# Six-layer decoder kernel: the last cross attention's mask moves from a TensorE product into VectorE's row maximum, and each expert stage runs one block less

**Profiler page.** One profiled execution on the slowest core, in us unless ns is written; L12 is line 12 of the kernel. 1 busy time (PEld: TensorE's weight loads), 2 busy tenths in 40 slices (PEclk: granted clock), 3 DMA queues, 4 the chain that ended last, 5 costly groups with the idle time before them and its releaser, 6 DMA issues. The chain is left out here.

```text
span 4514.9 us, 100102 instructions
## 1 busy us (share of the span) xinstructions
PE 3916.9 (87%) x33128; PEld 3174.9 (70%) x33128; DVE 2713.2 (60%) x7291; ACT 1961.2 (43%) x4070; POOL 2259.9 (50%) x2482
## 2 busy tenths in 40 slices
PE   6998799964889999688969996999999998499991
PEld 5777577643578888677757774767677776399991
DVE  4775566568944443355546663777777775855553
ACT  2554355533223323222224443666666664155550
POOL 2332322123056666565645542676667674256665
PEclk8999899966999999899979997999999998599996
DMA  1000000001279999777710003434443441265653
GB/s 53 1 0 1 30 12 9 3 29 44 94 236 299 300 299 302 236 258 256 257 49 1 0 1 99 107 85 104 104 104 97 96 106 38 88 228 211 226 194 119
DMA packets 294493, 539.05 MB, mean 119 GB/s; under 512 B 37760, under 2 KB 136449, under 8 KB 283265
## 3 DMA queue, kind: packets, MB, share of 16 engines
q1 hardware_dynamic: 153600, 338.81, 22.3%
q0 software_dynamic: 107264, 136.38, 12.1%
q10 hardware_dynamic: 33408, 60.83, 3.5%
HBM read 378.60 MB, written 140.51 MB: 115 GB/s over the span
## 5 line engine op out<-in xcount | busy, mean ns | idle before, releaser
L2049 POOL DMA_INDIRECT L_ffn_xin<-zs,L_ffn_listed x464 | 501.0, 1080 | 298.6 <-issue 165.0
L562 POOL TENSOR_TENSOR L_xattn_p<-L_xattn_p,L_xattn_rsum 128x1024 f32<-128x1024 f32 x256 | 484.2, 1891 | 222.9 <-DVE L_xattn_rsum L664 219.5
L2409 POOL DMA_INDIRECT L_ffn_back<-ys,L_ffn_slots x320 | 310.9, 971 | 203.8 <-DVE x_res L2426 85.3
L2081 PE MATMUL L_ffn_bank<-L_ffn_xT,L_ffn_w 128*128 128x256 f32 x1536 | 367.4, 383 | 4.9 <-ACT L_ffn_xT L2148 3.1
L599 DVE TENSOR_REDUCE L_xattn_negmax<-L_xattn_scores 128x2 f32<-128x1024 f32 x256 | 310.4, 1212 | 80.4 <-PE L_xattn_scores L771 80.4
L1305 ACT ACTIVATE L_attn_pT<-L_attn_bank 128x384 f32<-128x384 f32 x512 | 223.3, 488 | 296.5 <-PE L_attn_bank L1411 157.1
L698 ACT ACTIVATE L_xattn_p<-L_xattn_scores,L_xattn_negmax 128x512 f32<-128x512 f32 x512 | 346.4, 687 | 5.3 <-DVE L_xattn_negmax L599 4.5
L2148 ACT ACTIVATE L_ffn_xT<-L_ffn_bank 128x512 f32<-128x512 f32 (+1 forms) x232 | 137.8, 594 | 409.2 <-DVE L_ffn_yo L2307 193.9
L2081 PEld LDWEIGHTS L_ffn_bank<-L_ffn_xT,L_ffn_w 128*128 128x128 f32 x1536 | 279.0, 192 | 38.7 <-issue 5.1
L783 PE MATMUL L_xattn_turned<-ident,L_xattn_p 128*128 128x128 f32 x2048 | 270.0, 275 | 27.7 <-POOL L_xattn_p L562 27.7
L2300 DVE TENSOR_TENSOR L_ffn_hid<-L_ffn_sg,L_ffn_bank 128x256 f32<-128x256 f32 x192 | 80.9, 422 | 328.5 <-issue 189.9
(11 more groups left out here) (385 smaller groups left out, 11435.0 us busy)
## 6 DMA issues: line engine op xcount, KB each, us to landing
L_ffn_w<-in_L_ffn_w SPq DMA_DIRECT2D x80, 1024.0 KB
L_ffn_w<-in_L_ffn_w SPq DMA_DIRECT2D x192, 384.0 KB
ys<-L_ffn_yo ACTq DMA_DIRECT2D x232, 256.0 KB
kv<-kv_v_row SPq DMA_DIRECT2D x128, 256.0 KB
L_xattn_mask<-in_L_xattn_mask POOLq DMA_DIRECT2D x256, 128.0 KB, 2.5
L_xattn_k_raw<-kv SPq DMA_DIRECT2D x128, 256.0 KB, 2.6
L_xattn_v<-kv SPq DMA_DIRECT2D x16, 2048.0 KB, 9.5
kv<-kv_k_row SPq DMA_DIRECT2D x96, 256.0 KB
```

Of the source, the lines that this page charges most:

```text
L562: pool.tensor_tensor(p[:, s % 4, :, :], p[:, s % 4, :, :], rsum[:, s % 2, :, None].to_broadcast([P, 2, c.keys]), ALU.mult).then_inc(n_read ...
L2049: pool.indirect_dma_start(xin[j % U][:, t, :], None, zs, bass.IndirectOffsetOnAxis(ap=listed[:, 2 * j + t:2 * j + t + 1], axis=0)).then_in ...
L2081: return pe.matmul(out, a[0], b[0], start=first, stop=last)
L2409: pool.indirect_dma_start(back[:, i % NG, :], None, ys, bass.IndirectOffsetOnAxis(ap=slots[:, tile, k:k + 1], axis=0)).then_inc(b_in[i % N ...
```

**Starting point.**

- median of three runs: 4519.63 us (4510.0 to 4520.34)
- the profiled execution: 4516.43 us
- its span, first to last instruction: 4514.9 us
- mean granted clock of TensorE: 0.921 of 2.4 GHz
- TensorE, VectorE, GpSimd, ScalarE busy in the span: 87%, 60%, 50%, 43%
- L0_ffn blocks: about 1256 to 1860 us
- L1_xattn, the last cross attention: about 2753 to 3800 us
- L1_ffn blocks: about 3940 to 4430 us

**Computes.**

```python
# last cross attention (L1_xattn): 16 heads of 64, 256 keys of a source and 256 of a grid
k_new = concat([keys @ Wk.T + bk, key_grid @ Wgk.T + bgk], axis=1)   # 512 keys
v_new = concat([values @ Wv.T + bv, key_grid @ Wgv.T + bgv], axis=1)
att = einsum('bhqd,bhdk->bhqk', q, k_new) * 64 ** -0.5
att_k = where(attention_mask, -inf, att[..., :256])                  # the grid's keys are never masked
att = softmax(concat([att_k, att[..., 256:]], axis=-1))
out = einsum('bhqk,bhkd->bhqd', att, v_new) @ Wo.T + bo
# experts: L0_ffn takes 8 of 64 experts for a row, L1_ffn 2 of 8
```

**Change tried.** The mask becomes bytes in SBUF, with an empty second half for the grid's keys, and is loaded by SP. `row_max` adds it to the scores, writes the sums to `p` and takes their minimum in two operations (one for each head); the query weights and biases carry the factor -1/8 / 2^64, and the operation multiplies by `SHRINK` = 2^64, so that a masked score becomes 2^64. The exponentials read `p` in place of the scores. TensorE's mask product and its wait are gone; `scores` waits for the maximum of two steps before. `rest_of_keys` moves from VectorE to GpSimd. SP's value load gets a wait for the last values product of the sequence before. The expert stages run 191 and 39 blocks, with guards for the last pass of their loop.

```diff
-PLAN_BLOCKS = {"L0_ffn": 192, "L1_ffn": 40}
+PLAN_BLOCKS = {"L0_ffn": (B * S * 8 - 64) // S + 64, "L1_ffn": (B * S * 2 - 8) // S + 8}
...
+    SHRINK = 2.0 ** 64
...
-        mask = sb("mask", [P, 4, 2, S], BF16)
+        mask = sb("mask", [P, 4, 2, c.keys], U8)
...
             def _(sp):
+                def load_mask(b, s):
+                    if exists(b):
+                        seq = slice(b, b + 1) if isinstance(b, int) else bass.ds(b, 1)
+                        sp.dma_start(mask[:, s % 4, :, 0:S], ins["mask"][seq, s // TT * 2:s // TT * 2 + 2, s % TT * P:(s % TT + 1) * P, :].rearrange("b h p k -> p (b h) k")).then_inc(mask_in[s % 4], 16)
...
                     for g in range(PAIRS):
+                        for s in (2 * g, 2 * g + 1):
+                            ahead, s_ahead = later(b, s, 2)
+                            if exists(ahead):
+                                sp.wait_ge(m_ready, ahead * NS + s_ahead + 1)
+                                sp.sem_inc(load_tick, 1)
+                                load_mask(*later(b, s, 6))
                         if exists(b + 1):
...
                             if g == 0 and not (isinstance(b, int) and b == -1):
+                                sp.wait_ge(a_ready[O7 % 2], made(b, O7))
+                                sp.sem_inc(load_tick, 1)
                                 load_values(b + 1, 1 - u)
...
             def _(pool):
-                for s in range(4):
-                    load_mask(0, s)
+                pool.memset(mask[:, :, :, S:c.keys], 0).then_inc(mask_padded, 1)
                 pool.wait_ge(gp_set, 2)
+
+                def rest_of_keys(b, g):
+                    if exists(b):
+                        pool.wait_ge(k_rounded, b * PAIRS + g + 1)
+                        pool.tensor_tensor(kT[1][:, g % KR, :], k_raw[:, g % KR, :], kT[0][:, g % KR, :].bitcast(F32), ALU.subtract).then_inc(k_split, 1)
...
-                        ahead, s_ahead = later(b, s, 2)
-                        if exists(ahead):
-                            pool.wait_ge(s_ready, ahead * NS + s_ahead + 1)
-                            load_mask(*later(b, s, 6))
+                        if s % TT:
+                            rest_of_keys(*next_group(b, s - 1))
                         if s == 3:
                             inverse_deviation(b + 1)
...
                 def row_max(b, s):
                     if exists(b):
-                        dve.wait_ge(s_ready, b * NS + s + 1)
-                        dve.tensor_reduce(negmax[:, s % 2, :], s_ps[s % 2][:, :, :], AX.X, ALU.max, negate=True).then_inc(m_ready, 1)
+                        n = b * NS + s
+                        if isinstance(n, int) and n == 0:
+                            dve.wait_ge(mask_padded, 1)
+                        if not (isinstance(n, int) and n < 4):
+                            dve.wait_ge(t_ready[1], n - 3)
+                        dve.wait_ge(mask_in[s % 4], b * 64 + s // 4 * 16 + 16)
+                        dve.wait_ge(s_ready, n + 1)
+                        dve.sem_inc(max_tick, 1)
+                        for i in range(2):
+                            e = dve.tensor_tensor_reduce(p[:, s % 4, i, :], s_ps[s % 2][:, i, :], mask[:, s % 4, i, :], SHRINK, 3e38, ALU.add, ALU.min, negmax[:, s % 2, i:i + 1])
+                        e.then_inc(m_ready, 1)
...
-                        if s % TT:
-                            rest_of_keys(*next_group(b, s - 1))
...
-                        n = b * NS + s
-                        if not (isinstance(n, int) and n < 4):
-                            act.wait_ge(t_ready[1], n - 3)
-                        act.wait_ge(m_ready, n + 1)
+                        act.wait_ge(m_ready, b * NS + s + 1)
                         for i in range(2):
-                            e = act.activation(p[:, s % 4, i, :], s_ps[s % 2][:, i, :], ACT.Exp, bias=negmax[:, s % 2, i:i + 1], accum_out=lsum[:, s % 2, i:i + 1])
+                            e = act.activation(p[:, s % 4, i, :], p[:, s % 4, i, :], ACT.Exp, scale=-1.0, bias=negmax[:, s % 2, i:i + 1], accum_out=lsum[:, s % 2, i:i + 1])
...
                     if not (isinstance(n, int) and n < 2):
-                        pe.wait_ge(p_ready, n - 1)
+                        pe.wait_ge(m_ready, n - 1)
...
-                    pe.wait_ge(mask_in[s % 4], b * 64 + s // 4 * 16 + 16)
-                    for i in range(2):
-                        e = pe.matmul(out[:, i, 0:S], low_ident[:, :], mask[:, s % 4, i, :], start=False, stop=True, skip_group_check=True)
...
-        GROUPS = NB // U
+        GROUPS = (NB + U - 1) // U
...
                 def take(g, c):
+                    if not exists(g, c):
+                        return
```

More of the change, by code:

```diff
@@ L398, in wide_attention_phase @@
         bo = sb("bo", [P, D])
-        low_ident = sb("low_ident", [P, P], BF16)
-        loads = [(bq, "bq"), (bo, "bo"), (low_ident, "low_ident")]
+        loads = [(bq, "bq"), (bo, "bo")]
         stats = sb("stats", [P, TT, 6])
@@ L514, in _ @@
                     load_keys(0, g)
+                for s in range(4):
+                    load_mask(0, s)
                 load_values(0, 0)
@@ L532, in _ @@
             def _(pool):
-                def load_mask(b, s):
-                    if exists(b):
-                        seq = slice(b, b + 1) if isinstance(b, int) else bass.ds(b, 1)
-                        pool.dma_start(mask[:, s % 4, :, :], ins["mask"][seq, s // TT * 2:s // TT * 2 + 2, s % TT * P:(s % TT + 1) * P, :].rearrange("b h p k -> p (b h) k")).then_inc(mask_in[s % 4], 16)
                 def inverse_deviation(b):
@@ L2454, in _ @@
                 pool.wait_ge(pad_set, 1)
-        rows = max(PLAN_BLOCKS.values()) * S
+        rows = (max(PLAN_BLOCKS.values()) + 1) * S
         zs = nc.dram_tensor("zs", (B * S, D), F32).ap()
```

28 lines of the change are left out of this document (14 added, 14 removed).

**After the run.** New time over old: 0.9875, so faster.

The changed kernel takes 4461.33 us in the median of four runs (4455.65 to 4470.12), beside 4519.05 for the kernel before: ratio 0.9875, 95% interval 0.9856 to 0.9893. That is faster, 58 us, where the prediction's sum had 81.5. The profiled execution took 4456.93 us (span 4455.9); against the profile of before the span is 59.0 us shorter.

The account below looks back on a forecast made before the run. TensorE was taken to bound the last cross attention, transfers the first experts. Gains of 57 (16 sequences of 3.56), 5.5, 4, 3 and 12 sum to 81.5 us: 4516.4 becomes 4435, forecast 4434, range 4412 to 4474.

Parts of the forecast that it names:

- start of the stage to the first scores: Attention's start: up to 7.18 us of gap before GpSimd's power could go; 4 taken, as rounding of query weights holds the chain.
- Mask product, 0.225 a step: TensorE between scores and turning: dropping the mask product saves 0.225 us a step, 3.6 a sequence; bounds 0.10 and 0.39.
- The lower bound's idea: Mask product's lower bound, 0.10 us a step: one of the turning's eight products, 0.13, shows in its place.
- Query products: Steps 10, 12 and 14 wait for VectorE's rest of the previous queries: 0.22 us lost in each, 0.66 a sequence.
- Power gap: GpSimd's idle time before its power, blamed on its mask transfers, goes: 0.47 us a sequence, 5.5 more in the first.
- Keys' rests: Moved to GpSimd, they end step 1's chain 0.60 us sooner, in place of two masks' 0.45: +0.15 a sequence.
- Row maximum: On VectorE, two operations take 1.32 to 1.80 us a step for 1.21; total 2.65 to 3.05, under TensorE's 3.6: nothing shows.
- Masks on SP, exponentials from SBUF, scores that wait for the maximum: All hidden, costing nothing; a mask behind the values lands after 10.2 us, with 14.6 us until VectorE needs it.
- Experts: One block less in each expert stage: 3.0 us in the first, 11.95 in the second.
- The gap that stays: First rival, chance 0.12: the gap is the power's own cost behind a long GpSimd operation; gain 48 us, or 4468.
- The maximum at half rate: Second rival, chance 0.05: VectorE's new maximum takes 2.4 us a step, a pair 7.92; slower than before, 4552 us.
- Late masks: Third rival, chance 0.05: masks land late behind the values, 16 us lost per microsecond beyond 14.6; no change, near 4515.

Follow-up runs that it names:

- experiment 6: Kernel before without its two mask products a step, scores left unmasked: 4533.07 us beside 4535.25, ratio 1.0001.
- experiment 8: Changed kernel, attention written out; queries' rests ahead of values' rests: 4415.87 us, 0.9778; last values' rest also moved: 4418.2, 0.9779; that move alone: 4425.04, 0.9807.
- experiment 5: Changed kernel with the byte masks issued by GpSimd again, after the same maxima: 4530.09 us, ratio 0.9999.
- Experiment 4: Kernel before, VectorE's loop padded to 409 instructions: 4546.45 us, ratio 1.003; second run, changed kernel with keys' rests back on VectorE: 4509.19, 0.9946.
- experiment 3: Changed kernel with the attention's loop over sequences written out on all engines, no jump back: 4450.83 us, ratio 0.9826.
- before_longer: Kernel before with 4 or 5 idle semaphore increments behind each reciprocal in VectorE's loop, 409 instructions in place of 265: 4546.45 us, ratio 1.003.
- no_product: Kernel before without its two mask products a step, masks still loaded and waited for: 4533.07 us, ratio 1.0001.
- experiment 1: Changed kernel with idle semaphore increments at the start of VectorE's program, moving its loop: 150 gave 4481.02 us (0.9891), 60 gave 4469.95 (0.9869).
- masks_gpsimd: Changed kernel with the byte masks issued by GpSimd again, keys' rests staying on GpSimd: 4530.09 us, ratio 0.9999.

**Why the prediction was right, and where its sum was not.**

The mechanism was right: TensorE was the bound, its steps got shorter and nothing of the three rivals came. The sum was 22.5 us too large; 17.3 of that are one term that was not in it, and 5 lie in a phase that the change hardly touches. A sequence without a jump behind it takes 48.54 + 10.63 = 59.2, as forecast. By the stretches of the two profiles:

| part | predicted | measured |
|---|---|---|
| up to the stage's first instruction (predicted: one block less in the first experts) | 3.0 | 2.5 |
| start of the stage to the first scores | 4 | 5.4 |
| first sequence, up to its step 15 | 9.1 | 10.2 |
| steps 2 to 14 of fourteen sequences | 38.3 | 37.9 |
| nine turns without a jump | 7.4 | 7.0 |
| six turns with a jump | 5.0 | -12.4 |
| last sequence from step 2 | 2.7 | 1.5 |
| after the last scores (second experts) | 12.0 | 6.8 |
| sum | 81.5 | 59.0 |

(The predicted column splits 3.56 a sequence into 0.825 for the steps 15, 0 and 1, three masks and the 0.15 of the keys' rests, and 2.735 for the others. The measured column is the difference of two profiled executions, rounded line by line.)

**Mask product, 0.225 a step.** Scores to turning did fall from 1.12 to 0.89. But the turning now takes 1.03 until the next product starts, where the kernel before had 0.97 in a step with a values' product (3206.42 - 3205.45, TensorE's rows below), so a step gained 0.17 to 0.18 (3.97 to 3.80). The lower bound's idea, a turning product that shows in its place, was half true.

```profile
3205.45 1.04 PE L783 MATMUL L_xattn_turned<-ident,L_xattn_p 128*128 128x128 f32 x8
3206.42 1.95 PE L838 MATMUL L_xattn_bank<-L_xattn_pT,L_xattn_v 128*64 128x256 f32 x16
```

By itself the term was worth nothing (experiment 6). It came out in the sum because the same change gave GpSimd room; that the other engines were just as late in the kernel before was not in the prediction.

**Query products.** Exactly as said: 3.50 before and after, and the rest on VectorE ends the wait; experiment 8 gives the 0.15 back by moving that rest.

**Power gap.** The cause named, the transfers that GpSimd issues, was right (experiment 5). Its size was read from one sequence, 0.47; step 5 went from 4.92 to 3.80 in the mean, 1.12 in place of 0.47 + 0.225. This made up for the masks, and so 2.71 came for 2.735 in steps 2 to 14: two errors, one sum.

**Keys' rests.** Out of the chain of step 1 they brought what was said: a plain turn fell by 11.40 - 10.63 = 0.77 for 0.825. GpSimd took them at 1.28 without TensorE waiting for one. What the prediction did not see is that VectorE could not have kept them.

**Row maximum: the step that failed.** Its busy time was right, two operations at 0.685 that start 0.61 apart, 1.3 a step with the read of the accumulator. What the prediction costed was only busy time. The change also gave VectorE's loop 145 more instructions: four in place of one for a maximum, new waits, an increment. The rows at a jump back were never read, though TensorE's gap of 2.31 stood there in the kernel before. A turn with a jump was forecast to gain 0.825 and lost 2.06: 6 x 2.9 = 17.3 us. Experiment 4 makes that gap in the old kernel by length alone, and experiment 3 removes it.

**Masks on SP, exponentials from SBUF, scores that wait for the maximum.** Costed at nothing, and nothing shows: no row of VectorE in the stage waits for a mask. The two masks a sequence that stand behind the values land after 8.6 and 4.0 us in the median and 9.4 at most (of the 192 masks whose landing the trace tells), close to the 10.2 that the prediction worked out and under the 14.6 that it had.

**Experts.** That the first experts brought 2.5 for 3.0 is luck. The changed kernel entered that phase 5.3 us later (933.5, before 928.3, though nothing ahead of it was changed), gained about 1.0 from the first gather to the last, where the lost block lies, and the rest behind the blocks and in the layer after. In the second experts a block was sized at 11.95 from eight copies; from first to last copy it is 11.78. The other 5 us are the first block, which the change did not touch: from the first weight rest to the first copy 23.30 us before, 28.07 after. TensorE's waits around it, before (from 3935 us) and after (from 3883 us):

```profile
PE L_ffn_bank L2075 <- DMA L_ffn_xin<-zs,L_ffn_listed: 6.9, 2, 5.6
```
```profile
PE L_ffn_bank L2088 <- DMA L_ffn_xin<-zs,L_ffn_listed: 11.9, 2, 6.5
```

The second gather of rows lands later. It was so in every run of the changed kind (27.6 to 29.0). Of the two runs made from the kernel before, with 40 blocks, `before_longer` has 27.85 and `no_product` 23.0. What decides between 23 and 28 stays open.

**The rivals.** The gap that stays has no support left: the same power shows none once SP issues the masks. The Trainium skill ("GPSIMD Engine Reference", section 2.1, Instruction dispatch) has about 6 us for the first call of freshly loaded code; the size fits, but the runs tie this gap to the landing of the transfers that GpSimd issues. The maximum at half rate: 1.3 a step, where that rival needed 2.4. Late masks: not once; the doubling of a mask's time that the prediction tried there was its own, as the page that it names gives no factor.

**What to carry to other kernels.**

When an engine runs in a loop, count its instructions, waits and semaphores included, and read the rows at a jump back by themselves: an engine whose loop grows can begin to stand at every jump, and a clean sum of busy times does not show it. Where three engines are about equally late, taking work from one gains nothing until the others get room as well (here 0 us for the product alone, 0 for the change without SP's issues, 58 for all parts and the two blocks); so price a part with the others left out before trusting the sum. And when an engine executes in order, look for work that is ready but stands behind a rest that nobody needs yet.

**What the runs showed of the hardware that was not expected.**

- At a jump back VectorE stood 1.65 to 2.8 us with loops of 409 to 430 instructions and not visibly with 265; TensorE about 2 us with some 1900 or 2100 instructions, weight loads counted. At the same time the queue q14 took about 100 packets of 8 KB in place of 71, two of them close behind each jump (experiment 4). The Trainium skill ("Runtime: NRT & Kernel Launch", Instruction fetch mechanics) says that a taken branch to code outside the two blocks of 256 instructions that an engine holds must wait for a fetch. The fetch agrees with these runs. The size does not, as 410 instructions placed within two such blocks by the compiled program (experiment 1) still stood 2.6 us a jump, unless the program is shifted when it is loaded. Between 265 and 410 the bound was not searched.
- On GpSimd a drain behind a transfer that the engine has issued itself waits for its landing: the power behind the drain starts 0.78 to 0.80 us after it in 28 of 32 sequences of two kernels (experiment 5). With the transfers on SP the same drain costs 0.14 us.
- Behind waits of 2.31 and 1.92 us, some 5 us apart, the granted clock was 0.55 over the next 3.4 us. Behind one wait of 2.31, in the kernel before, a values' product kept its 1.95; but at the first of that kernel's jumps the clock fell behind a single wait of 1.9, so these rows do not tell what decides.
- The masks' rows of 256 bytes raised the packets under 512 bytes from 37760 to 103008 on the page, and a mask of 64 KB still landed in 2.0 us in the median, where the one of 128 KB had 2.5. With GpSimd issuing the same bytes (`masks_gpsimd`) the packets under 512 bytes are 37472, and a mask lands in 2.4. The loss that the Trainium skill ("DMA: Bandwidth & Descriptors", Specifications) has for such transfers does not show in this time.
